# A sandwich of causal attention and a mixture of experts on one core: attention in items of half the queries, all eight PSUM banks shared, and another rule for the order of the work

**Profile.** One profiled execution on the slowest core, in us unless ns is written; L12 is line 12 of the kernel. 1 busy time (PEld: TensorE's weight loads), 2 busy tenths in 40 slices (PEclk: granted clock), 3 DMA queues, 4 the chain that ended last, 5 costly groups with the idle time before them and its releaser, 6 DMA issues.

```text
span 2328.6 us, 36568 instructions
## 1 busy us (share of the span) xinstructions
PE 2019.8 (87%) x12707; PEld 927.3 (40%) x12707; DVE 1260.9 (54%) x2714; ACT 1088.8 (47%) x1696; POOL 875.9 (38%) x1113
## 2 busy tenths in 40 slices
PE   4889999998999999999998999888979769999940
PEld 2534343443344344334443343333335434454420
DVE  3477767665666666555656666555625412222248
ACT  1357666655555565555555676554543312222200
POOL 3822442333344333334343233332324512222239
PEclk9979998899999999999998999988989979999975
DMA  4433322121221211111111111101112179999988
GB/s 158 153 132 124 132 106 94 53 72 66 74 81 61 65 47 62 60 54 59 44 38 53 37 48 44 38 27 30 29 57 80 42 249 326 339 336 337 337 260 305
DMA packets 185265, 274.26 MB, mean 118 GB/s; under 512 B 93415, under 2 KB 93415, under 8 KB 185104
## 3 DMA queue, kind: packets, MB, share of 16 engines
q1 hardware_dynamic: 158256, 233.03, 29.7%
q0 software_dynamic: 24576, 35.07, 6.2%
q10 hardware_dynamic: 2272, 4.06, 0.5%
HBM read 162.56 MB, written 147.46 MB: 133 GB/s over the span
## 4 chain that ended last, share of the span: by engine, by line
PE 64%; DVE 11%; DMA 8%; issue 7%; POOL 3%; ACT 3%; DVEq 2%; SPq 1%; POOLq 1%; ACTq 0%
PE ps L816 10%; PE ps L774 8%; PE ps L747 6%; PE ps L942 5%; DVE rmax L1235 5%; PE ps L798 5%; PE ps L841 5%; DMA gx<-dispatch_scratch 4%; PE ps L870 4%; PE ps L893 4%; PE ps L974 3%; PE ps L877 3%; POOL dispatch_scratch L1555 2%; PE ps L825 1%; PE ps L762 1%
## 5 line engine op out<-in xcount | busy, mean ns | idle before, releaser
L1235 DVE TENSOR_REDUCE rmax<-ps 128x1 f32<-128x512 f32 (+3 forms) x1280 | 755.3, 631 | 426.1 <-PE ps L779 306.9
L1053 ACT ACTIVATE pr<-ps 128x1024 f32<-128x1024 f32 (+3 forms) x768 | 587.6, 810 | 263.8 <-PE ps L798 259.7
L774 PE MATMUL ps<-kT,qT 48*128 48x512 f16 (+3 forms) x1536 | 388.4, 351 | 49.8 <-DVE rmax L1235 41.1
L816 PE MATMUL ps<-pr,v_ones 128*32 128x512 f32 (+3 forms) x3072 | 345.3, 523 | 12.6 <-POOL pr L1530 10.3
L1530 POOL TENSOR_SCALAR_AFFINE_SELECT pr<-pr 128x512 f32<-128x512 f32 x256 | 162.1, 640 | 381.9 <-ACT pr L1053 381.5
L798 PE MATMUL ps<-qT,kT 50*128 50x512 f16 (+3 forms) x1536 | 284.0, 341 | 24.4 <-ACT pr L1053 15.6
L774 PEld LDWEIGHTS ps<-kT,qT 48*128 48x128 f16 x1536 | 116.0, 95 | 416.1 <-DVE rmax L1235 230.3
L1555 POOL DMA_INDIRECT dispatch_scratch<-x,slot_i x192 | 190.4, 992 | 173.7 <-DVE slot_i L1327 118.5
L747 PE MATMUL ps<-wqkv_sb,xT 128*128 128x288 f32 (+1 forms) x512 | 209.3, 522 | 6.0 <-ACT xT L1012 4.1
L1588 POOL DMA_INDIRECT acc_scratch<-eo,etok x64 | 98.8, 1544 | 275.4 <-DVE eo L1377 267.5
L942 PE MATMUL ps<-gu_sb,gxT 128*128 128x384 f32 x512 | 190.0, 495 | 0.0
(11 more groups left out here) (149 smaller groups left out, 2571.2 us busy)
## 6 DMA issues: line engine op xcount, KB each, us to landing
gu_sb<-w_gu_dram SPq DMA_DIRECT2D x64, 768.0 KB, 6.8
dn_sb<-w_dn_dram SPq DMA_DIRECT2D x64, 384.0 KB, 8.5
dispatch_scratch<-blank SPq DMA_DIRECT2D x64, 288.5 KB, 2.6
gx<-dispatch_scratch SPq DMA_DIRECT2D x64, 288.5 KB, 5.0
rotated_scratch<-qkv SPq DMA_DIRECT2D x32, 384.0 KB, 2.5
grp<-rotated_scratch SPq DMA_DIRECT2D x32, 384.0 KB, 3.5
xin<-x_dram SPq DMA_DIRECT2D x32, 256.0 KB, 2.8
xres<-x_dram SPq DMA_DIRECT2D x32, 256.0 KB, 2.9
```

The lines of the kernel that those rows point to most:

```text
L774: last = pe.matmul(o, qT[gi % 2][r:r + SROWS, half, h // 2, q % QPH * P:(q % QPH + 1) * P], kT[gi % 2][r:r + SROWS, kh * HALF:kh * HALF + ...
L816: last = pe.matmul(ps[32 * h:32 * h + 32, 6, c0:HALF], v_ones[gi % 2][:, kt, :], pr[(NP * gi + i) % SLOTS][:, h, 0:HALF - c0], start=kt == ...
L1053: act.activation(pr[n % SLOTS][:, 2 * pair:2 * pair + 2, 0:HALF - c0], ps[:, 2 + 2 * pair:4 + 2 * pair, 0:HALF - c0], ACT.Exp, scale=facto ...
L1235: dve.tensor_reduce(dst[:, heads[0] % 2, heads[0] // 2:heads[0] // 2 + n, q % QPH], ps[:, bank_of["u", gi, u], 0:n * w].rearrange("p (h k) ...
```

**Timings so far.**

- median of 3 runs: 2351.9 us (2351.0 to 2371.87)
- profiled execution: 2330.35 us, its span 2328.6 us
- PE busy: 2019.8 us, 87%
- DVE busy: 1260.9 us, 54%
- ACT busy: 1088.8 us, 47%
- POOL busy: 875.9 us, 38%
- shares of the chain that ended last: PE 64%, DVE 11%, DMA 8%, issue 7%

**Computes.**

```python
def attention(x, Wq, Wk, Wv, Wo):          # B, S, _ = 4, 1024, 512
    q, k, v = project_and_split(x)          # 32, 8 and 8 heads of 16
    q, k = _apply_rope(q, cos, sin), _apply_rope(k, cos, sin)
    k, v = jnp.repeat(k, 4, axis=1), jnp.repeat(v, 4, axis=1)
    scores = jnp.einsum('bhqd,bhkd->bhqk', q, k) / jnp.sqrt(jnp.float32(HEAD_DIM))
    scores = jnp.where(causal[None, None], scores, neg)
    probs = jax.nn.softmax(scores.astype(jnp.float32), axis=-1)
    out = jnp.einsum('bhqk,bhkd->bhqd', probs, v)
    return out.transpose(0, 2, 1, 3).reshape(B, S, D_MODEL) @ Wo

def _moe(xf):                               # gate over 64 experts, top 6, capacity 128
    scores = jax.nn.softmax(xf @ gate_w.T, axis=-1)
    topk_w, topk_idx = jax.lax.top_k(scores, K)
    ...                                     # dispatch, silu(g) * u, down, weighted sum
    shared = jax.nn.silu(xf @ shared_gate_w.T) * (xf @ shared_up_w.T) @ shared_down_w.T
    return (routed + shared).reshape(b, s, h)

x = x + _layernorm(attention(_layernorm(x)))
x = x + _layernorm(_moe(_layernorm(x)))
```

**Patch.** Attention is done in 64 items, each a key head of one sequence with half of the queries: the eight items of the first half of a sequence, then the eight of the second half. An item of the first half needs only four rotated tiles and four key tiles; the keys of the first half are so transposed twice. Tiles of a first half go on to the output projection before the second half is done. The transposed scores and the outputs no longer own banks: all eight banks are handed out by the plan, transposed scores in adjacent pairs, at most two score units of the first kind held at a time, and three banks kept for scores and outputs. The plan takes for each engine the operation with the smallest sum of start time and aim, and adds 0.10 us to the start of an operation of TensorE whose array form differs from that before it. Projections and the like are one operation of all their chunks where each chunk was one. The router's logits are the first 64 columns of the shared expert's gate matmul. The late weights are loaded after the query and key weights are scaled. Durations in the plan are new numbers.

```diff
+def score_units(half):
+
+    out = []
+    for kh in range(half + 1):
+        for q in range(QPH * half, QPH * (half + 1)):
+            w = min(HALF, (q + 1) * P - HALF * kh)
+            if 2 * w <= HALF:
+                out += [(q, kh, w, (parity, parity + 2)) for parity in range(2)]
+            else:
+                out += [(q, kh, w, (h,)) for h in range(REP)]
+    return out
+
+
+NI = 2 * NG
+UNITS = [score_units(0), score_units(1)]
+NU = [len(units) for units in UNITS]
+PUNITS = [[(kt, max(0, kt * P - half * HALF)) for kt in range(QPH * (half + 1))] for half in range(2)]
+NP = [len(units) for units in PUNITS]
...
+def place_of(it):
+    b, rest = divmod(it, 2 * KVH)
+    return b, rest // KVH, rest % KVH
...
+def clear_after(j):
+    if j < E:
+        return j // 8, j % 8
+    return KVH + (j - E) // 4, 6 * ((j - E) % 4)
...
-SHARED_BANKS = (0, 1, 7)
-LATE_BANKS = (2, 3, 4, 5, 6)
+BANKS = tuple(range(8))
+UCAP = 2
+H0 = 0.32
+AHEAD = 2
+SWITCH = 0.10
+BIAS = 0
+URGE = 1
+ULEAD = -0.15
+ALEAD = 0.11
+ASTEP = 0.105
+CLAG = 0.055
+CSTEP0 = 0.12
+CSTEP1 = 0.1
...
-            at = b - 1 + 0.06 + 0.70 * (t + 1) / TT if b else -1 + 0.1 * t
+            at = b + (H0 if t >= QPH else 0) - ALEAD - ASTEP * (QPH - 1 - t % QPH)
...
+                op(s_qk, ("qk", n, part), "pe", DC * (w / 600 + 0.006), at - 0.10 + 0.05 * part, ("xtc", n), bank=("q", n, part))
...
+        def when(it):
+            b, half, g = place_of(it)
+            return b + (H0 + (1 - H0) * g / KVH if half else H0 * g / KVH)
...
+            op(s_gl, ("gl", it), "sp", 0.1, tpp - 0.6 * dp, *[("rs", TT * b + t) for t in range(QPH * (half + 1))],
...
+            for j in range(2):
+                cols = (2 * HALF, HALF * (half + 1))[j]
+                op(s_stk, ("stk", it, j), "pe", 0.45 * cols / 1024, tpp + (0.3 + 0.05 * j) * dp, ("lo", it),
...
+                op(s_u, ("u", it, u), "pe", len(heads) * (w / 2400 + (0.057 if diag and len(heads) > 1 else 0.02)), t_u,
+                   ("stc", it, 1), ("fin", far) if far is not None else None, bank=("u", it, u), lane=heads[0] % 2)
...
+                    kd = 2 * k + p - AHEAD
+                    op(s_st, ("st", it, i, p), "pe", n_cols / 2400 + 0.008, t_i,
+                       ("exp", *p_unit(kd // 2), kd % 2) if kd >= 0 else None, ("mr", it), bank=("s", it, i, p))
...
+                op(s_pv, ("pv", it, i), "pe", 0.04 + n_cols / 600, t_i + 1.2 * step, ("exp", it, i, 1),
+                   ("mask", it, i) if diagonal(half, kt) else None, ("v", it) if i == 0 else None,
+                   ("rt", far) if i == 0 and far is not None else None, bank=("v", it) if i == 0 else None)
...
-            at = b + 1 + 0.03 + 0.9 * t / TT
+            at = b + (1 if t >= QPH else H0) + CLAG + (CSTEP1 if t >= QPH else CSTEP0) * (t % QPH)
             e = 1 / 300
-            op(s_al, ("al", n), "sp", 0.06, at - 0.01, *([("as", KVH * b + g, x) for g in range(KVH) for x in range(2)]),
+            op(s_al, ("al", n), "sp", 0.06, at - 0.01, *[("as", KVH * (2 * b + t // QPH) + g) for g in range(KVH)],
...
-            for c in range(DC):
-                op(s_wo, ("wo", n, c), "pe", 0.865, at + (2 + c) * e, ("atc", n), bank=("w", n) if c == 0 else None)
...
+            op(s_wo, ("wo", n), "pe", DC * 0.86, at + 3 * e, ("atc", n), ("x1", n - 2) if n >= 2 else None, bank=("w", n))
...
-                op(s_lg, ("lg", n, c), "pe", 0.20, at + 18 * e, ("x2c", n), bank=("l", n) if c == 0 else None)
...
+            op(s_gu, ("gp", n), "pe", DC * 0.75, at + 18 * e, ("x2c", n), ("hd", n - 1) if n else None,
+               ("pos", n - 2) if n >= 2 else None, bank=("g", n))
...
-            return self.DRAIN + self.LAT
-        return self.DMA if engine == "sp" else self.LAT
+            return 0.24
+        return {"sp": self.DMA, "act": 0.17, "dve": 0.09, "pool": 0.12}[engine]
...
-        free_at = {bank: 0.0 for bank in SHARED_BANKS}
-        occupant = dict.fromkeys(SHARED_BANKS + LATE_BANKS)
-        sts_left = 2 * NP * NG
-        raws_left = 2 * NG
+        free_at = {bank: 0.0 for bank in BANKS}
+        occupant = dict.fromkeys(range(8))
         ready = {}
+        self.start = {}
+        held_u = held_s = held_v = 0
+        self.switches = 0
+        forms = {"u": "half", "st": "half", "pv": "strip"}
...
-                    at = max(at, pe_issue, max(lanes) if lane is None else lanes[lane])
+                    lane, mine = self.lane.get(name), forms.get(name[0], "full")
+                    busy = max(lanes) if lane is None or mine != form else lanes[lane]
+                    if mine != form:
+                        busy += SWITCH
...
-                bank = None
+                banks = ()
                 if name in self.takes_bank:
-                    if not free_at:
+                    need = 2 if name[0] == "st" else 1
+                    if name[0] == "u" and held_u >= UCAP:
                         continue
-                    bank = min(free_at, key=lambda k: (max(at, free_at[k]), -free_at[k]))
-                    at = max(at, free_at[bank])
-                key = (at, self.aim[name])
-                if best is None or key < best[0]:
-                    best = (key, i, name, bank)
-            if best is None:
+                    if len(free_at) < need:
+                        continue
+                    if name[0] not in ("st", "pv") and len(free_at) - need + 2 * held_s + held_v < 3:
+                        continue
+                    if need == 2:
+                        pairs = [(k, k + 1) for k in free_at if k + 1 in free_at]
+                        if not pairs:
+                            continue
+                        banks = min(pairs, key=lambda v: (max(at, free_at[v[0]], free_at[v[1]]), -free_at[v[0]] - free_at[v[1]]))
+                    else:
+                        banks = (min(free_at, key=lambda k: (max(at, free_at[k]), -free_at[k])),)
+                    at = max([at] + [free_at[k] for k in banks])
+                key = (at + URGE * self.aim[name], at)
+                if engine == "pe" and mine != form:
+                    key = (key[0] + BIAS, at)
+                if engine not in best or key < best[engine][0]:
+                    best[engine] = (key, i, name, tuple(sorted(banks)))
+            if not best:
                 raise ValueError("no operation can follow")
-            (at, _), i, name, bank = best
+            (_, at), i, name, banks = min(best.values(), key=lambda v: v[0][1])
...
+            held_u += (name[0] == "u") - (name[0] == "red")
+            held_s += (name[0] == "st") - (name[0] == "exp")
+            held_v += (name in self.takes_bank and name[0] == "pv") - (name[0] == "raw")
...
-            if name[0] == "st":
-                sts_left -= 1
-            elif name[0] == "exp" and not sts_left and name[1] == NG - 1 and name[2] == NP - 1:
-                for k in range(2):
-                    free_at[2 + 2 * name[3] + k] = end + self.LAT
-                    occupant[2 + 2 * name[3] + k] = ("st", name[3])
-            elif name[0] == "raw":
-                raws_left -= 1
-                if not raws_left:
-                    free_at[6] = end + self.LAT
...
+            def load_group(it):
+                b, half, g = place_of(it)
+                n = QPH * (half + 1)
                 for k in range(2):
-                    sp.wait_ge(rot_out[k], 16 * (TT // 2) * (b + 1))
-                if gi >= 2:
-                    sp.wait_ge(low_ready, gi - 1)
-                    sp.wait_ge(v_ready, gi - 1)
-                sp.dma_start(grp[gi % 2][:], rot_t[TT * b:TT * (b + 1)].rearrange("t p c -> p t c")[:, :, GW * g:GW * (g + 1)]
-                             ).then_inc(grp_in[gi % 2], 16)
-
-            def place_maxima(gi, half):
-                sp.wait_ge(maxT_copied, 2 * gi + half + 1)
+                    sp.wait_ge(rot_out[k], 16 * (TT // 2 * b + n // 2))
+                if it >= 2:
+                    sp.wait_ge(low_ready, it - 1)
+                    sp.wait_ge(v_ready, it - 1)
+                sp.dma_start(grp[it % 2][:, 0:n, :], rot_t[TT * b:TT * b + n].rearrange("t p c -> p t c")[:, :, GW * g:GW * (g + 1)]
+                             ).then_inc(grp_in[it % 2], 16)
...
+            def stack_transpose(it, j):
+                half = place_of(it)[1]
+                pe.wait_ge(low_ready, it + 1)
+                free_bank(("k", it, j))
+                bank = psh[bank_of["k", it, j]]
                 if j == 0:
-                    pe.wait_ge(low_ready, gi + 1)
-                free_bank(("k", gi, j))
-                bank = psh[bank_of["k", gi, j]]
-                for t in range(TT):
-                    if j < 2:
-                        src = stk_q[:, REP * t + 2 * j:REP * t + 2 * j + 2, :, :].rearrange("p h k d -> p (h k d)")
-                    else:
-                        src = stk_k[:, t, :, :, :].rearrange("p r k d -> p (r k d)")
```

(96 more changed lines are left out.)

556 lines of the change are left out of this document (259 added, 297 removed).

**Forecast.** TensorE was taken to bound the stage; gains of 60, 33, 30 and 12 us less 10 us for key transposes summed to 125 us, of which 70%, about 90 us, was counted: 2262 us, range 2185 to 2338.

**Outcome.** Faster: a run takes 5.3% less time than it did.

The changed kernel takes 2238.7 us (median of 4 runs, 2224.8 to 2258.5) beside 2356.9 us of the kernel before on the same chips; the ratio is 0.947, interval 0.9395 to 0.9545. It is 5% faster. Some executions of every kernel come out longer at a lower clock: a median counts all of them, a ratio leaves those out. The profiled execution took 2241.86 us, its span 2240.1 us.

The account below looks back on a forecast made before the run.

Parts of the forecast that it names:

- TensorE bounds the stage: Attention stage, 300 to 1,500 us: TensorE busy 1,125 of 1,200 us, VectorE 753, ScalarE 696; gains must come from TensorE.
- Changes of array form: TensorE's order in the stage: about 1,500 changes at 0.10 us, 150 us hidden; saving two in five gives 60 us.
- A third of the idle time in the steady part: Attention: shared banks let scores run ahead of late reductions, saving a third of about 100 us idle, 33 us.
- the mechanism named for the other side: Attention: late shared banks and less work to hide the maxima chain; idle 6% to 9%, about 2385 us; slower chance 0.08.
- the two terms that were too high: TensorE in attention: two in five changes of array form saved, 60 us; a third of idle time saved, 33 us.
- Ends: Both ends of the stage: half the tiles suffice to start, half as many are left over; 30 us for both.
- Logits: Router logits joined to the gate matmul: 39 us for 32 tiles, wider gate matmuls return most, some 12 us stay.
- repeated key transposes: Key transposes on TensorE: 128 repeated at 0.077 us cost 10 us.
- The discount: Whole sum: 70% of 125 us counted, about 90 us, as two in five and a third may be too high.

**Why the prediction was right: the right direction and size, from a sum that left out the clock.**

**The main cause.** The kernel got 118 us shorter, 2356.9 to 2238.7 us. In the profiled executions the first stage (attention and everything per token tile) became 151 us shorter (1875.4 to 1724.0 us), and the loop over the experts, whose code is the same, 62 us longer. About 72 of the 151 us are TensorE's work at full clock, about 62 are its clock, which stood at half for 128 us of the stage where it had for 253, and 17 are idle time. Of the 72 us, 360 fewer changes of array form make about 36 at 0.10 us each, an estimate, and the joined logits about 14, while the repeated key transposes take 12. The other 34 us stand in no term of the sum. About 19 of them, by an estimate from the traces, are the scores: TensorE spent 492.9 us at full clock on them before and 460.2 after, of which 144 fewer changes out of this form explain 14. Their matmuls on the two halves of the rows ran together more often: of 768 matmuls of the first scores with 512 columns, 166 were followed by the next within 0.03 us before, 224 after, and 124 with the banks dealt out as before. The last 15 us aren't accounted for.

Of the parts of the change, the changed kernel loses most without the sharing of all eight banks: with the banks dealt out as before, and all else of the change kept, it took 2442.4 us, 204 more, and 3.3% more than the kernel before. Starting and ending attention by half sequences was worth 78 us (2316.8 us without it), the charge for a change of form 54 (2292.4 us without it), the joined logits about 14 (2252.4 us without it, within the noise). By the ratios these are 203, 74, 67 and 11 us. They add up to far more than the 118 us of the whole, so the parts lean on each other: the charge alone, put into the kernel before, gave 0.7%. Shared banks alone, in the kernel before, were not run, and neither were the new way to pick the next operation (smallest sum of start and aim) and the new durations taken back alone.

**TensorE bounds the stage.** Right. It was busy 1,125 of 1,200 us in the steady part before and 1,125 of 1,200 after; what changed is how much it got done, 8,593 matmuls instead of 8,075.

**Changes of array form: 0.10 us each, about 1,500, two in five saved, 60 us.** The price was about right: 765 changes fewer in the kernel before took 82.8 us of its work away, 0.108 us each, and in the trace two matmuls of one form overlap by 0.16 us and two on the sides of a change by 0.07. The Trainium skill, page "TensorEngine Tiling (Array Packing)", section "Key Properties", says that changing the tiling mode drains TensorE, and by these overlaps the trace agrees. The count was nearly right (1,576). The share was too high: 360 went, 23%, worth 36 to 39 us. And what such a saving comes to was misjudged: it isn't income by itself. In the kernel before it came with more half-speed time (253 to 358 us) and idle time, and only 7 to 16 us of the 83 arrived. In the changed kernel without the charge 54 us were lost although only 168 changes were added, and of these 54 the work at full clock is 6.

**A third of the idle time in the steady part, 33 us.** This step missed. Idle time there was 113 us before and 115 after. The waits for VectorE's reductions did go from 40 to 15 us, as was argued for shared banks. But the chain of the row maxima gave it back: TensorE waits 32 us for the transfer that puts them into the queries, before 6. This was the mechanism named for the other side, at 26 us of waits; idle time as a whole didn't rise from 6% to 9% as it would have had it, but stayed.

**The term that was missing: the clock.** Nothing in the sum stood for it, though the profile of the kernel before showed a granted clock of 0.94 in the steady part. After, it was 0.98, and this is worth about 62 us over the stage. Over whole executions, loop included, the clock took 195 us before and 152 after. It stood in for the two terms that were too high. Most falls come right behind waits of TensorE. Here is one in the kernel before: a stretch of normal work, one with little, the one after it at half clock, and the next (us, busy us and instructions of PE, PEld, DVE, ACT and POOL, PEclk, DMA share, GB/s), and the wait in the timeline.

```profile
1222.00:1227.00 5.00, 4.77 (x48) 1.86 (x48) 4.75 (x13) 1.92 (x4) 2.24 (x5) 1.00 0.36 95
1227.00:1230.00 3.00, 0.72 (x6) 0.28 (x4) 1.60 (x5) 1.14 (x3) 0.00 (x0) 1.00 0.96 275
1230.00:1240.30 10.30, 9.14 (x37) 4.93 (x38) 5.18 (x12) 3.85 (x10) 5.14 (x8) 0.50 0.18 51
1240.30:1250.00 9.70, 9.19 (x54) 3.13 (x53) 7.16 (x19) 7.62 (x10) 0.84 (x3) 1.00 0.05 18
...
1231.07 0.29 PE L798 MATMUL ps<-qT,kT 50*128 50x128 f16 x2 [3.35 <-ACT pr L1053]
```

TensorE waited 3.35 us for one exponential. The clock fell a microsecond before this wait was over, and stayed at 1.2 GHz instead of 2.4 for 10.3 us. In the half-clock stretch TensorE is 89% busy, and that busy time hides the loss. The Trainium skill, page "TensorE: Matmul & The Clock Gate", section "What's actually happening", says that a clock gate passes half of the pulses or all of them by how busy the engine has been recently; the trace agrees as to the two levels, for its clock record holds only 0.5 and 1. Nearly the same total of idle time, 113 and 115 us, went with 29 falls in the steady part before and 17 after. So the sum of the waits doesn't set the clock. How they are spread probably does, but a fall at 1,271 us of the kernel before came with next to no wait ahead of it, so it isn't shown to be all.

**Ends, 30 us.** TensorE's first product with the values came 28 us sooner (122.9 to 94.5 us), and idle time there fell by 14 us (39.2 to 25.6 up to these points). The end of the stage behind the last product shrank from 155 to 93 us, but idle time in it only from 37 to 31 us. By idle time the ends gave 19 us; taking the early start and the early end away cost 78. So the early ends do more than the idle time at them says: without them TensorE also waited more in the steady part, 57 us for the maxima instead of 32, and half-speed time in the stage was 265 us instead of 128. That work from the tiles, left for the end, is missing there to fill gaps is the likely reason, not a shown one.

**Logits, 12 us, and repeated key transposes, 10 us.** Both sizes fit. With the logits apart the kernel took 14 us more, within the noise, and 14 us more of work at full clock; the transposes of keys went from 19.7 to 31.8 us of busy time. The reason given for the first, that wider gate matmuls return most of 39 us, did not hold: 64 more columns cost them 10.3 us of busy time. Of the 33 us by which TensorE was busy longer with the logits apart, 18 were lost clock.

**The discount.** The sum was 125 us and 70% of it was taken, for shares that might be too high. They were too high, by some 55 us in two terms (22 and 33). The clock, 62 us, and the scores, which both had no term, more than made up for them in the stage, and the longer loop took part of that back. That the measured 118 us lie near the full sum is luck in this balance.

**What stays open.** Why TensorE's clock fell more in the kernel with fixed banks (496 us at half speed) than in the kernel before (253), when idle time differed by only 27 us, isn't explained by the waits alone; nor is it with the charge in the kernel before (358 us, idle time 6 us more). That scores on one half of the rows run alone behind a late bank fits most of the 18 us of busy time that went, beyond the clock, when reductions were halved, and part of the gain of the change; no run isolates it. Nor is it shown how much of the 118 us the loop took back, as its length is known for one execution of each kernel only.

**What to carry to other kernels.**

Where the profile shows a granted clock under 1, put it into the sum as a term of its own: half of the half-speed time is the most that can be had, and it hides in busy time. A rule for the order of the work that saves time on the bounding engine can lengthen the waits on the others: here it gave 0.7% with fixed banks and some 2% to 3% with shared ones, so free the buffers first, then order. And work from a neighbouring stage seems to fill gaps of this one, so the early end of a piece can be worth more than the idle time at the end (here 78 us beside 19).

**What the runs showed of the hardware that was not expected.**

The expert loop, whose code is the same in all eight kernels, took from 372 to 434 us in the profiled executions. In nearly each of its 16 rounds of four experts TensorE stands still for more than 1.2 us, waiting for rows that a transfer brings. Before, this wait is under 2 us in all rounds but the first; in the changed kernel it is over 3 us in most, and TensorE goes on at half clock. In the changed kernel (start, us, engine, line, and the idle time before):

```profile
1923.60 1.88 PE L1018 MATMUL ps<-dn_sb,ehT 96*128 96x512 f32 x4
1928.72 1.11 PE L993 MATMUL ps<-id_f,gx 128*128 128x128 f32 x4 [3.24 <-DMA gx<-dispatch_scratch]
```

The stretches around it, the wait, the work behind it, and the rest of the round (columns as for the stretches above):

```profile
1924.00:1928.70 4.70, 1.48 (x4) 0.38 (x2) 1.23 (x3) 0.13 (x1) 1.46 (x1) 0.84 1.07 344
1928.70:1936.20 7.50, 7.48 (x18) 4.36 (x19) 0.36 (x1) 1.31 (x3) 0.09 (x1) 0.65 0.97 268
1936.20:1951.50 15.30, 13.00 (x50) 7.47 (x49) 3.39 (x8) 3.59 (x8) 4.64 (x3) 1.00 0.87 252
```

The wait comes again in the next round, 27 us later. The transfers moved 275 GB/s over this loop, where the kernel before kept 320. A likely course, which no run tests: at half clock TensorE takes its rows and weights late, so the next transfers are issued late and the next rows come late. The clock record has 13 such falls in this loop and 1 in that of the kernel before, and in both one more where TensorE's work ends. The Trainium skill, page "TensorE: Matmul & The Clock Gate", section "HAM oscillation — how this bites in real kernels", describes a kernel in which a wait for a transfer in each step puts the engine back to the low clock each time, and the trace agrees, with these 13 falls in 16 rounds. The loop took 379 us in one other kernel, 402 in another and 421 to 431 in four, with and without the change, so that the long form isn't shown to be the change's doing; what starts it was not tried.
